# Attention and feed-forward block: the youngest value tile written in place, and the last batch's side work in another order

**Profile.** How to read it: one execution, slowest core, us unless ns; L and a number is a source line. 1 busy time by engine, 2 the same in 40 slices (tenths; PEclk the granted TensorE clock), 3 DMA queues, 4 the chain that set the end, 5 groups by cost and what they waited for, 6 DMA issues and landing times.

```text
span 2761.7 us, 50939 instructions
## 1 busy us (share of the span) xinstructions
PE 2671.3 (97%) x18056; PEld 1682.4 (61%) x18056; DVE 2029.2 (73%) x3378; ACT 1746.8 (63%) x3055; POOL 940.8 (34%) x1481
## 2 busy tenths in 40 slices
PE   7998889999999999999999999999999999999987
PEld 5554546666666666666666666666666666655557
DVE  5666657777777777777777777777777777667758
ACT  3666566666666666666666666666666666666643
POOL 2222223333333333333333333333333333333327
PEclk9999999999999999999999999999999999999998
DMA  8445435545645545555655555554654654543440
GB/s 220 127 113 142 126 108 166 167 134 141 170 134 148 163 132 150 163 139 144 163 139 143 165 143 138 167 143 139 162 145 139 170 146 121 150 132 95 128 166 22
DMA packets 409501, 393.68 MB, mean 143 GB/s; under 512 B 38944, under 2 KB 365984, under 8 KB 409248
## 3 DMA queue, kind: packets, MB, share of 16 engines
q1 hardware_dynamic: 335248, 350.11, 46.2%
q10 hardware_dynamic: 74000, 40.33, 5.0%
HBM read 140.39 MB, written 108.00 MB: 90 GB/s over the span
## 4 chain that ended last, share of the span: by engine, by line
PE 87%; DVE 4%; DMA 4%; issue 2%; POOL 2%; SPq 0%; ACT 0%; ACTq 0%; POOLq 0%; DVEq 0%
PE context L1447 32%; PE score L1437 26%; PE side L1414 18%; PE side L1383 6%; PE context L1383 4%; DVE neg_max L1082 1%; DMA v_pair<-v_scr 1%; DMA w<-w 1%; DVE c_out L1031 1%; DMA v_scr<-e_ring 1%; PE side L1389 1%; POOL w L631 1%; PE context L1462 0%; SPq L430 0%; DVE stats L1035 0%
## 5 line engine op out<-in xcount | busy, mean ns | idle before, releaser
L840 ACT ACTIVATE e_ring<-score,neg_max 128x1024 f32<-128x1024 f32 x1024 | 1140.6, 1114 | 757.8 <-DVE neg_max L1082 748.6
L1082 DVE TENSOR_REDUCE neg_max<-score 128x1 f32<-128x1024 f32 x1024 | 1222.1, 1217 | 505.2 <-PE score L1437 504.7
L1447 PE MATMUL context<-e_ring,v_scaled 128*64 128x512 f32 x4096 | 942.2, 602 | 13.7 <-POOL v_scaled L663 13.6
L1437 PE MATMUL score<-q,k_own 64*128 64x512 f32 x3072 | 832.1, 402 | 30.9 <-ACT e_ring L840 30.9
L1437 PE MATMUL score<-q,k_moved 64*128 64x512 f32 x3072 | 832.3, 402 | 2.8 <-ACT e_ring L840 2.2
L1437 PEld LDWEIGHTS score<-q,k_own 64*128 64x128 f32 x3072 | 541.4, 185 | 288.8 <-ACT e_ring L840 227.1
L1447 PEld LDWEIGHTS context<-e_ring,v_scaled 128*64 128x64 f32 x4096 | 273.1, 137 | 549.7 <-issue 489.3
L1437 PEld LDWEIGHTS score<-q,k_moved 64*128 64x128 f32 x3072 | 541.4, 185 | 68.4 <-ACT e_ring L840 13.4
L663 POOL TENSOR_TENSOR v_scaled<-v_pair,e_inv 128x128 f32<-128x128 f32 x512 | 202.5, 400 | 1001.7 <-DVE e_inv L1086 959.5
L1414 PE MATMUL side<-xt,w 64*128 64x512 f32 x3024 | 507.3, 389 | 7.6 <-DMA w<-w 4.0
L1414 PEld LDWEIGHTS side<-xt,w 64*128 64x128 f32 x3024 | 398.7, 185 | 63.1 <-DMA w<-w 6.7
(11 more groups left out here) (217 smaller groups left out, 2962.7 us busy)
## 6 DMA issues: line engine op xcount, KB each, us to landing
k_moved<-k_own SPq DMA_DIRECT2D x256, 256.0 KB, 3.6
w<-w SPq DMA_DIRECT2D x126, 320.0 KB, 4.9
v_pair<-v_scr SPq DMA_DIRECT2D x63, 512.0 KB, 5.8
c_scr<-c_out ACTq DMA_DIRECT2D x63, 512.0 KB, 3.5
c_low_scr<-c_out SPq DMA_DIRECT2D x63, 512.0 KB, 3.4
c_in<-c_scr SPq DMA_DIRECT2D x56, 512.0 KB, 3.9
c_in<-c_low_scr SPq DMA_DIRECT2D x56, 512.0 KB, 4.9
v_scr<-v_out SPq DMA_DIRECT2D x104, 256.0 KB, 2.3
```

The source lines that it names most:

```text
L840: act.activation(e_ring[:, (2 * kt + h) % (2 * E_KEYS), :], score[h][:, :], ACT.Exp, bias=neg_max[:, kt % 2, h:h + 1], accum_out=e_sum[:, ...
L1082: dve.reduce_max(neg_max[:, kt % 2, h:h + 1], score[h][:, :], AX.X, negate=True).then_inc(max_done, 1)
L1437: mm = pe.matmul(score[h][:, halves(c)], k[rows, kp, keys], q_tile(qp, par, c)[rows, :], start=term == 0, stop=term == 2)
L1447: mm = pe.matmul(context[head_rows(h), halves(c)], v_scaled[:, kt % E_KEYS, head_rows(h)], e_ring[:, (2 * kt + h) % (2 * E_KEYS), halves(c ...
```

**Timings so far.**

- time, median of three: 2763.1 us (2761.56 to 2764.66)
- the profiled execution: 2763.66 us, span 2761.7 us
- TensorE matmul: 2671.3 us busy, 97%
- VectorE: 2029.2 us, 73%
- ScalarE: 1746.8 us, 63%
- GpSimd: 940.8 us, 34%
- mean granted TensorE clock: 0.989
- chain that ended last: 87% TensorE, 4% VectorE, 4% DMA

**Computes.**

```python
x = x + layernorm(attention(layernorm(x)))    # 8 batches, 1024 rows, 256 wide, float32
x = x + layernorm(ffn(layernorm(x)))

# attention: 16 heads of 64
q, k, v = (einsum('bsd,hpd->bhsp', x, w) + b for each)
attn = softmax(q @ k.T / 8, axis=2)           # over the queries, so each key has its own sum
out = concat_heads(attn @ v) @ l_w.T + l_b
# ffn: x_prev is x moved by one row
r = sigmoid((mu_r * x + (1 - mu_r) * x_prev) @ W_r.T)
k = (mu_k * x + (1 - mu_k) * x_prev) @ W_k.T
out = r * (square(relu(k)) @ W_v.T)
```

**Modification.** Two things. First, the pair load of a batch's first pair brings seven of the eight value tiles, and is issued at the start of the slot before as for other pairs; VectorE adds the bias to the eighth straight from the value bank into the pair's tile (own_pair). The wait for the stored tile moves to the next slot's load. Second, in the last batch the feed-forward products feed_k and feed_r go into the third place, into the side banks, and the whole output projection into the fourth; the mix on VectorE and GpSimd, and the relu, tanh and one q/k copy on ScalarE come one or more key tiles earlier.

```diff
             def load_v(i, par):
+                stored = KT - 1 if i % PAIRS == 0 else KT
                 sp.wait_ge(v_scaled_done, i * 8)
-                sp.dma_start(v_pair[:, par, :, :], v_scr_slots[i]).then_inc(v_pair_dma[par], 16)
+                sp.dma_start(v_pair[:, par, 0:stored, :], v_scr_slots[i][:, 0:stored, :]
+                             ).then_inc(v_pair_dma[par], 16)
...
-                if early_v and not s.first:
+                if s.more and not s.first:
+                    if s.p in (0, PAIRS - 1):
+                        sp.wait_ge(v_out_dma, min(s.i, SLOTS - 8) * 32 + 16)
+                        sp.sem_inc(sp_passed, 1)
                     load_v(s.i + 1, 1 - s.par)
...
-                if s.more and not early_v:
-                    if s.pre:
-                        sp.wait_ge(v_out_dma, s.i * 32 + 48)
-                        sp.sem_inc(sp_passed, 1)
-                    load_v(s.i + 1, 1 - s.par)
...
             # GpSimd
+                if kt == KT - 1 and i % PAIRS == 0 and i > 0:
+                    pool.wait_ge(own_pair_done, i // PAIRS)
...
+                if not s.pre:
+                    split_mix(s.i - 10)
                 scale_v(s.i, s.par, 5)
...
-                if s.ffn:
+                if s.ffn and s.pre:
                     split_mix(s.i - 10)
...
             # ScalarE
                 exps_ahead(s, 6)
+                if s.qk and not s.pre:
+                    full_qk(s.i + 1, (s.p + 1) % PAIRS, 3)
                 exps_ahead(s, 7)
-                else:
+                elif s.pre:
                     split_next(s, 3)
+                if not s.pre:
+                    ff_relu(o, LAST_AT_K)
+                    ff_tanh(o, LAST_AT_R, False)
                 exps_ahead(s, 8)
...
             # VectorE
+            def own_pair(s):
+                if s.pre and s.p == PAIRS - 1:
+                    dve.wait_ge(v_done, v_at(s.i, 0))
+                    dve.wait_ge(v_scaled_done, (s.i + 1) * 8)
+                    dve.tensor_tensor(v_pair[:, 1 - s.par, KT - 1, :], AT_V0[:, 0:P], v_bias[:, 0:P],
+                                      ALU.add).then_inc(own_pair_done, 1)
...
                 if s.pre and not s.thin:
+                    own_pair(s)
                     in_v(s, V_ORDER[1])
...
             # TensorE, third place
-                    project_out(AT_OUT, (s.i - 7) * 32, groups=OUT_LAST[0])
+                    feed_k(s.i - 10, LAST_AT_K)
+                    if s.qk:
+                        pe.wait_ge(f_done, f_at(s.i + 1, 3))
+                    else:
+                        pe.wait_ge(tail_step, tail_at(s.i - 11, "product"))
+                    feed_r(s.i - 10, LAST_AT_R)
...
             # TensorE, fourth place
+                if not s.pre:
+                    pe.wait_ge(ff_step, ff_at(s.i - 10, "relu"))
+                    project_out(AT_OUT, (s.i - 7) * 32)
+                    pe.wait_ge(c_low_done, s.i + 2)
+                    transpose_y(s.i - 9, AT_Y)
+                    pe.wait_ge(ff_step, ff_at(s.i - 10, "tanh"))
+                    feed_v(s.i - 10, AT_V)
+                    return
```

More of the change, by code:

```diff
@@ L117, in attention_ffn_block @@
         bias_ready = sem("bias_ready")
+        own_pair_done = sem("own_pair_done")
         first_x_dma = sems("first_x_dma0 first_x_dma1")
@@ L209, in attention_ffn_block @@
         V_ORDER = (1, 0)
-        OUT, OUT_LAST = (None, range(4), range(4, PAIRS)), (range(3), range(3, 5), range(5, PAIRS))
+        OUT = (range(4), range(4, PAIRS))
         def f_at(n, u):
@@ L321, in attention_ffn_block @@
         AT_V0, AT_V1 = side[0][:, :], side[1][:, :]
+        LAST_AT_K, LAST_AT_R = side[0][:, 0:D], side[1][:, 0:D]
         AT_QK = (side[1][:, :], side[0][:, :], side[0][:, :], side[1][:, :])
@@ L525, in slot @@
             def slot(s):
-                early_v = s.more and s.p < PAIRS - 1
                 if s.xt:
@@ L662, in scale_v @@
                     pool.sem_inc(pool_passed, 1)
+                if kt == KT - 1 and i % PAIRS == 0 and i > 0:
+                    pool.wait_ge(own_pair_done, i // PAIRS)
+                    pool.sem_inc(pool_passed, 1)
                 pool.tensor_tensor(v_scaled[:, kt % E_KEYS, :].rearrange("p (h c) -> p h c", h=2),
@@ L846, in exps, with ff_relu, ff_tanh @@
                     exp_head(i, kt, h)
-            def ff_relu(n):
+            def ff_relu(n, bank):
                 act.wait_ge(ffk_done, n + 1)
                 act.wait_ge(ka_lo_done, n + 1)
-                act.activation(k_sq[:, :, :], AT_K.rearrange("p (c t) -> p c t", c=DC),
+                act.activation(k_sq[:, :, :], bank.rearrange("p (c t) -> p c t", c=DC),
                                ACT.Relu).then_inc(ff_step, 1)
-            def ff_tanh(n, full_bank):
+            def ff_tanh(n, bank, full_bank):
                 act.wait_ge(ffr_done, n + 2)
@@ L858, in ff_tanh @@
                 act.wait_ge(out_dma, n * 16 + 16)
-                act.activation(ff[:, :], AT_R, ACT.Tanh, scale=0.5).then_inc(ff_step, 1)
+                act.activation(ff[:, :], bank, ACT.Tanh, scale=0.5).then_inc(ff_step, 1)
             def ff_gate(n):
@@ L942, in slot @@
                     full_qk(s.i + 1, (s.p + 1) % PAIRS, 3)
+                if s.qk and not s.pre:
+                    full_qk(s.i + 1, (s.p + 1) % PAIRS, 3)
                 exps_ahead(s, 7)
-                if s.thin:
+                if s.thin or s.qk and not s.pre:
                     high_qk(s.i + 1, 1 - s.par, 3)
-                else:
+                elif s.pre:
                     split_next(s, 3)
+                if not s.pre:
+                    ff_relu(o, LAST_AT_K)
+                    ff_tanh(o, LAST_AT_R, False)
                 exps_ahead(s, 8)
@@ L957, in slot @@
                     exp_head(s.i + 1, 1, 0)
-                if s.ffn:
-                    ff_relu(o)
+                if s.ffn and s.pre:
+                    ff_relu(o, AT_K)
                 if s.more:
@@ L964, in slot @@
                     high_weights(s.p)
-                if s.ffn:
-                    ff_tanh(o, True)
+                if s.ffn and s.pre:
+                    ff_tanh(o, AT_R, True)
                 if s.post:
@@ L1241, in slot @@
                     tail_moments(f)
+                if not s.pre:
+                    mix_diff(o)
                 max_ahead(s, 4, 0)
@@ L1249, in slot @@
                     post_norm(n)
-                if s.ffn:
+                if s.ffn and s.pre:
                     mix_diff(o)
+                if not s.pre:
+                    mix_both(o)
                 inverse_ahead(s, 4)
@@ L1254, in slot @@
                 max_ahead(s, 5, 1)
-                if s.ffn:
+                if s.ffn and s.pre:
                     mix_both(o)
+                if not s.pre:
+                    mix_high(o)
                 max_ahead(s, 6, 0)
@@ L1281, in slot @@
                     in_v(s, V_ORDER[0])
+                    own_pair(s)
                     in_v(s, V_ORDER[1])
+                if not s.pre:
+                    tail_square(o)
                 if s.xt:
@@ L1596, in fourth_side @@
                     pe.wait_ge(weights_split, WEIGHT_PIECES)
+                if not s.pre:
+                    pe.wait_ge(ff_step, ff_at(s.i - 10, "relu"))
[5 more added lines that the diff above has]
+                    return
                 if s.out:
-                    project_out(AT_OUT, (s.i - 7) * 32, groups=(OUT if s.pre else OUT_LAST)[1])
+                    project_out(AT_OUT, (s.i - 7) * 32, groups=OUT[0])
                 if s.ffn:
@@ L1606, in fourth_side @@
                 if s.out:
-                    project_out(AT_OUT, (s.i - 7) * 32, groups=(OUT if s.pre else OUT_LAST)[2])
+                    project_out(AT_OUT, (s.i - 7) * 32, groups=OUT[1])
                 if s.ffn:
@@ L1610, in fourth_side @@
                         pe.wait_ge(xn_step, xn_at(s.i + 1, "low"))
-                    elif s.qk:
+                    else:
                         pe.wait_ge(f_done, f_at(s.i + 1, 3))
-                    else:
-                        pe.wait_ge(tail_step, tail_at(s.i - 11, "product"))
                     feed_v(s.i - 10, AT_V)
```

**Outcome.** Change in run time: -1.2%.

The changed kernel takes 2730.4 us (median of four, 2727.7 to 2732.8) against 2763.9 us for the kernel before in the same comparison: a ratio of 0.9884, 95% interval 0.9872 to 0.9896. That is 32 us, or 29 to 35 us by the interval. The profiled executions have spans of 2725.9 and 2761.7 us.

A forecast was written before the change was run, and what follows sets the result against it. TensorE, busy for 97% of the span, was taken to bound the kernel, leaving only its idle time. 11.5 us at the boundaries and 12 us in the last batch, 23.5 us off 2763.1 us, gave 2739.5 us, range 2734 to 2749 us.

The forecast's parts named there:

- both mechanisms: At batch boundaries, early loading of seven value tiles removes waits; in the last batch, longer products in side banks cover gaps.
- the 12 us for the last batch: Last batch: covering TensorE's gaps saves 7 x 1.5 us, and some 2 us in the last slot.
- The waits at the boundaries between batches: Seven batch boundaries: TensorE's waits for scaled values go, 8.0 + 4.5 us, less about 1 us for additions.
- seven additions: VectorE at the boundaries: seven more additions cost about 1 us; the same addition took 0.28 us in the opening.
- the 8.0 us for the first boundary: Behind the first batch, where the projection comes last in the slot: TensorE's wait for scaled values, 8.0 us, is won.
- A slot of the last batch: Each last-batch slot: gaps of 0.70, 0.86 and 0.22 us; the first two covered, 1.5 us a slot counted.
- The fear for ka_lo: Last-batch slots: ka_lo, a 0.22 us gap, may still be waited for, as GpSimd splits the weights ahead of it.
- The last slot: Last slot of the last batch: the new order saves some 2 us there.
- The strongest counter-case: Earlier last-batch work delays key tile 8's exponentials, boundary additions delay maxima: waits of 2 to 3 us a slot, about 2768 us.

**Why the prediction was wrong.**

The prediction was 2739.5 us with a range of 2734 to 2749 us. The direction and both mechanisms were right; the kernel took 2730.4 us. The main cause of the gain is idle time of TensorE that both parts take away, about half each: the value part by itself gave 15.6 us (ratio 0.9943, 0.9929 to 0.9958), the last batch's part by itself 16.4 us (ratio 0.9938, 0.9923 to 0.9953), both together 32 us (0.9884, twice). What failed is one term of the sum, the 12 us for the last batch. With that part alone it measured 16.4 us by the medians (13 to 21 us), and in the profile of that kernel 19.2 us: 12.6 us in slots 57 to 62, 2.5 us in slot 63 and 4.1 us behind the last copy of the context.

**The waits at the boundaries between batches** were put at 8.0 us for the first and 4.5 us for the other six, less 1 us for seven additions: 11.5 us. Slot 8, behind the first boundary, fell from 47.0 us to 39.4 us in the first profile of the changed kernel and to 40.9 us in the second, and the other six boundary slots, which were 0 to 1.4 us longer than their neighbours of 41.1 us, lost that excess, 4.9 us in all. That is 11 to 12.5 us, at the low end of the interval of 12 to 20 us around the 15.6 us by the medians; where the rest of those 15.6 us lies is open. With only the first boundary put back, the kernel took 2739.5 us against 2730.4 us (5.5 us more by the ratios), and slot 8 48.1 us. The additions cost nothing that can be seen: VectorE spent 0.29 us on each, and it is busy for 75% of the span.

That the 8.0 us for the first boundary came out near the measured 6.1 to 7.7 us is partly luck, by terms that the sum did not have. In the kernel before the granted clock stands at 1.00 from 360 to 370 us, and then, while TensorE works 1.9 of 10 us, falls to 0.76 and stays at 0.73 in the next ten (stretch; PE, PEld, DVE, ACT and POOL busy; granted clock, DMA share, GB/s):

```profile
370.00:380.00 10.00, 1.93 (x12) 0.97 (x12) 5.92 (x9) 5.61 (x10) 0.00 (x0) 0.76 0.69 209
380.00:390.00 10.00, 8.65 (x42) 4.42 (x44) 2.03 (x2) 0.77 (x1) 2.60 (x4) 0.73 0.53 124
```

So the 16 context products behind the wait ran partly at 1.2 GHz and took 5.69 us where 3.65 us is usual. The Trainium skill (TensorE: Matmul & The Clock Gate, Part 1: The HAM clock gate) says that TensorE's clock is either 1.2 or 2.4 GHz, set by how busy the array has recently been; by that rule a long wait is dearer than its idle time, and the trace agrees with those 2.0 us. Against it, the slot behind the boundary came so much earlier that its weights were not there: 2.2 us of a wait that was not there before. These give 8.0 + 2.0 - 2.2 = 7.8 us, which is what the first profile shows, with the clock at 1.00 behind 380 us. In the four other profiles of kernels with the new load at this boundary the clock there was 0.83 to 0.87, and the slot gained only 6.1 us.

**A slot of the last batch** was read as three gaps of 0.70, 0.86 and 0.22 us: for an exponential, for the low half of the context and for ka_lo (the low part of the squared relu, split off on GpSimd). The prediction took 1.5 us a slot, times seven, which is near the first two, 1.56 us, and left out ka_lo, since it feared that this would still be waited for. Slots 57 to 62 went from 40.92 to 38.79 us each, 2.1 us, in every kernel that had this part whole. The idle time that a row prints starts at the modelled end of the last matmul, and matmuls overlap: the projection products follow each other every 0.12 us but last 0.28 us each. What the engine loses is seen from start to start. In the timeline of the kernel before, the last products ahead of the three gaps are

```profile
2463.26 0.28 PE L1383 MATMUL side<-wl_hi,c_in 128*128 128x256 f32 x1
...
2472.03 0.28 PE L1383 MATMUL side<-wl_hi,c_in 128*128 128x256 f32 x1
...
2476.48 0.28 PE L1383 MATMUL side<-wl_hi,c_in 128*128 128x256 f32 x1
```

and the next products start at 2464.24, 2473.16 and 2476.98 us, so 0.98, 1.13 and 0.50 us later. Less the usual steps of 0.21 us into the scores and 0.12 us otherwise they cost 0.77 + 1.01 + 0.38 = 2.16 us, and the first two alone 1.78 us, not 1.56. The fear for ka_lo came true: a gap of about 0.3 us stands in that spot in the middle slots of the last batch of the changed kernel, and none of its wait rows names it. That the 2.16 us still meet the measured 2.1 us is due to two small gains that nobody had counted. The score products behind the first gap took 1.93 us from their first start to the first context product, and 1.72 us after the change, 0.2 us less. And the side products of the third and fourth place, gaps left out, took 6.40 us and then 6.25 us, since there are fewer blocks to start. The account is 2.16 - 0.32 + 0.21 + 0.15 = 2.20 us.

**The last slot** was put at 2 us. With the old order in that slot alone the kernel took 2738.4 us instead of 2730.4 us, and the way from the last copy of the context to the first product of the tail was 8.04 us instead of 3.78 us: 4.3 us. By the ratios to the kernel before the whole difference is 3.9 us. Three things are in it, and all were in the trace of before. The wait for the low half of the context, printed as 1.48 us, is 1.6 us from start to start. Behind it matmuls stood 0.21 us apart instead of 0.12 for about 3.2 us (2679.5 to 2682.7 us in the profile of before), which is some 1.4 us lost to the lower clock. And 18 feed-forward products used to stand behind the copy, where now nine more of the projection stand: nine products less, 1.1 us. These estimates add up to 4.1 us. The nine products that went ahead of the copy did not make slot 63 longer: it took 39.1 us with them and 39.4 us without, both at a granted clock of 0.91. The sum for the last batch becomes 7 x 2.1 + 4.3 = 19.0 us, for 12 us (the seventh slot's share lies between the last two copies of the context); with 11.5 us at the boundaries 30.5 us, and the time 2733 us. What is left to the measured 32 us is within the interval of 29 to 35 us.

**The strongest counter-case**, that the earlier mix, copy, relu and tanh hold up the exponentials of key tile 8, did not come about. In the changed kernel the exponentials of key tile 7 end at 2446.6 us, the copy, relu and tanh are done at 2447.69 us, and the exponential of key tile 8 starts at 2448.12 us, when its maximum is there. ScalarE had idle time at that very spot. The order in the last batch is worth much all the same: with the two transposes moved ahead of the projection the kernel took 2744.9 us, 14.1 us above the change on the same chip.

**The range** was too narrow at its low end. 2734 us is the sum with 5.5 us added to the gain, less than the mis-sizing of the last batch alone.

**What to carry to other kernels.**

A gap in a pipelined engine is measured from the start of the last instruction ahead of it to the start of the first behind it, less the usual step, and not by the printed idle time; for the small gaps here that was 20% more (2.16 us a slot for 1.78). A gap that recurs in each slot of a saturated engine and has its cover in hand (products that need nothing from the late tile) can be counted in full, less the gap that the new order opens (0.3 us a slot here). And the slot ahead of a tail, or of any stage with less to overlap, is to be read by itself: the same reordering gave 2.1 us in a middle slot and about twice that in the last.

Taking away a long wait also takes away the stretch at the lower clock behind it, wholly or in part, and uncovers the next transfer that was hidden by it (here the weights, 2.2 us of 8.0 us).

**What the runs showed of the hardware that was not expected.**

- The lower clock comes and goes between executions of the same kernel. Slot 63 of the changed kernel took 39.1 us in one profile and 36.6 us in the other; the granted clock in the first was 0.91 over slot 63, after 1.00 in the slots before. Slot 8 took 39.4 and 40.9 us, with 1.00 and 0.83 in the ten microseconds behind 380 us. Differences of 1 to 3 us in a single profile of a slot where TensorE waits are not evidence of a cause.
- A transfer on the path brings its spread with it. The pair load let GpSimd go on only 7.9 us after its issue at one boundary in one profile, where the median load landed after 5.9 us, and that slot was 4.4 us longer than its neighbours. At the first boundary before the change the stored tile (3.9 us) and the load behind it (3.1 us) stood back to back in the chain that ended last, a way out to memory and back for a tile that was already on the chip.
- A matmul can stand 0.3 us late without any row of waits for it: the first product on ka_hi came 0.49 us behind the transposes, where the next product came 0.17 us behind them in the kernel with the transposes first. Since ka_lo from GpSimd was done 0.15 us ahead of it, a wait for ka_lo is the likely cause; no run tested it alone.
